# Chunks of a two-stage attention kernel: row scores at four equal distances, normalising products on GpSimd

### Which function is being tuned?

```python
q_l = q.reshape(b, h, m, l, dh).mean(axis=3)
k_l = k.reshape(b, h, m, l, dh).mean(axis=3)
attn1 = softmax(einsum('bhid,bhjd->bhij', q, k_l))
attn2 = softmax(einsum('bhid,bhjd->bhij', q_l, k_l))
attn3 = softmax(einsum('bhid,bhjd->bhij', q_l, k))
attn2_inv = _moore_penrose_pinv(attn2, 6)
out = attn1 @ (attn2_inv @ (attn3 @ v))
h = h + out.reshape(b, n, d) @ Wout + bout
...
# experts: 2048 rows, 8 experts, rank 64, two per row
order = jnp.argsort(flat_e, stable=True)
tok = order // top_k
h = gelu(xr @ w1A[e].T @ w1B[e]); ye = h @ w2A[e].T @ w2B[e]
y = zeros.at[tok].add(flat_w[order][:, None] * out)
```

### Which lines change?

The GpSimd program takes over `normalise`, chunk by chunk, and its scatters and gathers are cut in groups that stand between the products of two chunks. VectorE keeps the transposes and the reciprocals, and its own work in the third and fourth batch (`normalise_rows`, `sum_rows`) is halved and put in two places of a chunk. TensorE issues the row scores in another order: each has value or projection products on both sides.

```diff
@@ -678,12 +678,12 @@
                 products(pool, step, b, waiting)
                 assert count[0] == POOL_STEPS, count[0]
 
-            def place_rows():
-
-                pool.wait_ge(S["r_zero"], 16 * (BLOCKS * BLOCK * D // P // 1024))
-                for n in range(FT):
-                    if n % 4 == 0:
-                        pool.wait_ge(S["r_rows"], n // 4 + 1)
+            def place_rows(g):
+
+                if g == 0:
+                    pool.wait_ge(S["r_zero"], 16 * (BLOCKS * BLOCK * D // P // 1024))
+                pool.wait_ge(S["r_rows"], g + 1)
+                for n in range(4 * g, 4 * g + 4):
                     for k in range(2):
                         j = 2 * n + k
                         pool.indirect_dma_start(
@@ -710,31 +710,55 @@
                     pool.wait_ge(S["f_out"], 2 * (c - 1))
                 rows(w2b_s[c % 2], w2b, up_rows[:, c:c + 1], "f_w2b")
 
-            def fetch_sums():
-
-                for i in range(2):
-                    pool.wait_ge(S[f"f_stored{i}"], 8 * DUOS)
-                for g in range(CH):
-                    if g >= 3:
-                        pool.wait_ge(S["c_done"], g - 2)
-                    for i in range(4):
-                        j = 4 * g + i
-                        pool.indirect_dma_start(
-                            sum_y[g % 3][:, i, :], None,
-                            y_dram, bass.IndirectOffsetOnAxis(ap=place[:, j:j + 1], axis=0)).then_inc(S[f"c_y{g % 3}"], 16)
+            def fetch_sums(g):
+
+                if g >= 3:
+                    pool.wait_ge(S["c_done"], g - 2)
+                for i in range(4):
+                    j = 4 * g + i
+                    pool.indirect_dma_start(
+                        sum_y[g % 3][:, i, :], None,
+                        y_dram, bass.IndirectOffsetOnAxis(ap=place[:, j:j + 1], axis=0)).then_inc(S[f"c_y{g % 3}"], 16)
+
+            def normalise(b, kp, g, par, w):
+                cp = C9 * b + kp
+                if cp == 0 and g == 0:
+                    pool.wait_ge(S["r_zero"], 16 * (BLOCKS * BLOCK * D // P // 1024))
+                pool.wait_ge(S["rt_ready"], 2 * cp + g + 1)
+                pool.wait_ge(S["u_ready"], past(2 * cp + g + 1))
+                if g == 0:
+                    pool.wait_ge(S["out_ps"], past(2 * cp) if first(kp) else past(2 * cp - 2))
+                pool.tensor_tensor(o_sb[par][:, g, 0:w], r_all[:, g, 0:w], u_sb[:, par, g, 0:w], ALU.mult).then_inc(
+                    S["o_ready"], 1)
+
+            def chunk(b, k):
+
+                for g in range(2):
+                    normalise(b, k, g, k % 2, 512 if k < CH else P)
 
             pool.wait_ge(s_const, 16)
             pool.wait_ge(s_xin, 32)
             angles(pool, step, 1, rnd)
-            for b in range(1, NB):
-                tokens(b)
-            pool.wait_ge(S["r_place"], 1)
-            fetch_weights(0)
-            fetch_weights(1)
-            place_rows()
-            for c in range(2, DUOS):
-                fetch_weights(c)
-            fetch_sums()
+            for b in range(NB):
+                if b + 1 < NB:
+                    tokens(b + 1)
+                if b == NB - 2:
+                    pool.wait_ge(S["r_place"], 1)
+                    fetch_weights(0)
+                    fetch_weights(1)
+                if b == NB - 1:
+                    for c in range(2, DUOS):
+                        fetch_weights(c)
+                    for i in range(2):
+                        pool.wait_ge(S[f"f_stored{i}"], 8 * DUOS)
+                    for g in range(3):
+                        fetch_sums(g)
+                for k in range(C9):
+                    chunk(b, k)
+                    if b == NB - 2 and 2 <= k < 6:
+                        place_rows(k - 2)
+                    if b == NB - 1 and k + 3 < CH:
+                        fetch_sums(k + 3)
 
 
         @block.scalar
@@ -1174,20 +1198,11 @@
                 n = w // 32
                 if g == 0:
                     dve.wait_ge(S["rd_ready"], cp + 1)
+                if cp:
+                    dve.wait_ge(S["o_ready"], 2 * cp - 1 + g)
                 dve.transpose(r_all[:, g, 0:w].rearrange("p (n h d) -> p n h d", n=n, h=2),
                               rd[:, 0:n, 2 * g:2 * g + 2].rearrange("p n (h o) -> p n h o", o=1).to_broadcast(
                                   [P, n, 2, DH])).then_inc(S["rt_ready"], 1)
-
-            def normalise(b, kp, g, par, w):
-                cp = C9 * b + kp
-                if cp == 0 and g == 0:
-                    dve.wait_ge(S["r_zero"], 16 * (BLOCKS * BLOCK * D // P // 1024))
-                dve.wait_ge(S["rt_ready"], 2 * cp + g + 1)
-                dve.wait_ge(S["u_ready"], past(2 * cp + g + 1))
-                if g == 0:
-                    dve.wait_ge(S["out_ps"], past(2 * cp) if first(kp) else past(2 * cp - 2))
-                dve.tensor_tensor(o_sb[par][:, g, 0:w], r_all[:, g, 0:w], u_sb[:, par, g, 0:w], ALU.mult).then_inc(
-                    S["o_ready"], 1)
 
             def text_out(b):
                 cp = C9 * b + CH
@@ -1202,28 +1217,25 @@
                     row_max(b, k + 1, 1, False)
                 if prev:
                     turn_denominators(b, k - 1, 512)
+                    reciprocals(b, k - 1, 512)
                 else:
                     landmark_values(b, 1)
-                if prev:
-                    reciprocals(b, k - 1, 512)
                 if k + 1 < CH:
                     row_max(b, k + 1, 2, False)
                 if prev:
                     turn_reciprocals(b, k - 1, 0, 512)
                 else:
                     mixed_values(b, 1)
+                between(0)
                 if k + 1 < CH:
                     row_max(b, k + 1, 3, False)
                 if prev:
                     turn_reciprocals(b, k - 1, 1, 512)
-                    normalise(b, k - 1, 0, 1 - par, 512)
                 if k < CH:
                     max_rows(b, k + 1, P if k + 1 == CH else 512)
                 if k + 2 <= CH:
                     row_max(b, k + 2, 0, k + 2 == CH)
-                if prev:
-                    normalise(b, k - 1, 1, 1 - par, 512)
-                between()
+                between(1)
 
             routed = [0]
 
@@ -1292,31 +1304,34 @@
                 if g == 3:
                     ins.then_inc(S["r_var"], 1)
 
-            def normalise_rows(g):
-
-                if g == 0:
+            def normalise_rows(g, half):
+
+                if g == 0 and half == 0:
                     dve.wait_ge(S["r_sd"], 1)
                     rstep(dve.reciprocal(fsd[:, 1, :], fsd[:, 0, :]))
-                dve.wait_ge(S[f"r_x{g}"], 32)
-                for j in range(4):
+                if half == 0:
+                    dve.wait_ge(S[f"r_x{g}"], 32)
+                for j in range(2 * half, 2 * half + 2):
                     n = 4 * g + j
                     ins = dve.tensor_scalar(xd[g][:, j, :], xd[g][:, j, :], fmv[:, n, 0:1], fsd[:, 1, n:n + 1],
                                             ALU.subtract, ALU.mult)
-                ins.then_inc(S["r_rows"], 1)
-
-            def sum_rows(g):
-
-                dve.wait_ge(S[f"c_x{g % 3}"], 16 * (g // 3 + 1))
-                dve.wait_ge(S[f"c_y{g % 3}"], 64 * (g // 3 + 1))
-                for k in range(2):
-                    for j in range(2):
-                        row = sum_x[g % 3][:, j, :]
-                        ins = dve.scalar_tensor_tensor(out=row, in0=sum_y[g % 3][:, 2 * j + k, :],
-                                                       scalar=ew_s[:, 2 * g + j, k:k + 1], in1=row,
-                                                       op0=ALU.mult, op1=ALU.add)
-                    if k == 0:
-                        rstep(ins)
-                ins.then_inc(S["c_done"], 1)
+                if half == 1:
+                    ins.then_inc(S["r_rows"], 1)
+
+            def sum_rows(g, k):
+
+                if k == 0:
+                    dve.wait_ge(S[f"c_x{g % 3}"], 16 * (g // 3 + 1))
+                    dve.wait_ge(S[f"c_y{g % 3}"], 64 * (g // 3 + 1))
+                for j in range(2):
+                    row = sum_x[g % 3][:, j, :]
+                    ins = dve.scalar_tensor_tensor(out=row, in0=sum_y[g % 3][:, 2 * j + k, :],
+                                                   scalar=ew_s[:, 2 * g + j, k:k + 1], in1=row,
+                                                   op0=ALU.mult, op1=ALU.add)
+                if k == 0:
+                    rstep(ins)
+                else:
+                    ins.then_inc(S["c_done"], 1)
 
             def turned_rows(c):
                 if c:
@@ -1337,30 +1352,28 @@
                 setup_sequence(b)
                 landmarks(b, last)
                 numerators(b, 1)
-                own = {0: {2: [entry_counts]},
-                       1: {2: [entry_places], 3: [lambda: row_statistics(0)], 4: [lambda: row_statistics(1)],
```

(42 more changed lines are left out.)

### Where does the old version spend its time?

How to read it: one execution, slowest core, us unless ns; L and a number is a source line. 1 busy time by engine, 2 the same in 40 slices (tenths; PEclk the granted TensorE clock), 3 DMA queues, 4 the chain that set the end, 5 groups by cost and what they waited for, 6 DMA issues and landing times.

```text
span 1157.0 us, 23222 instructions
## 1 busy us (share of the span) xinstructions
PE 988.3 (85%) x10056; PEld 547.7 (47%) x10056; DVE 698.1 (60%) x1113; ACT 506.5 (44%) x831; POOL 244.3 (21%) x349
## 2 busy tenths in 40 slices
PE   3688888899887897899878988899999988898888
PEld 1456542345664432346554323455666565532335
DVE  7658545785486458774686367752322367637874
ACT  1123464454135564452244745544343313564543
POOL 5523000000550000002570003603454230002210
PEclk9569898999779999999699989999999989998999
DMA  8000000001200001003020002324675410002321
GB/s 329 5 1 2 2 1 1 37 37 56 84 2 2 2 1 37 37 38 121 1 93 2 1 1 100 128 82 156 210 226 196 140 55 2 2 1 64 119 101 78
DMA packets 27919, 73.89 MB, mean 64 GB/s; under 512 B 5285, under 2 KB 6569, under 8 KB 27690
## 3 DMA queue, kind: packets, MB, share of 16 engines
q1 hardware_dynamic: 19754, 48.29, 11.4%
q0 software_dynamic: 8064, 24.13, 6.5%
HBM read 36.22 MB, written 36.18 MB: 63 GB/s over the span
## 4 chain that ended last, share of the span: by engine, by line
PE 67%; DVE 22%; ACT 5%; issue 4%; DMA 1%; POOL 0%; SPq 0%; DVEq 0%; ACTq 0%
PE ps L1767 10%; DVE m3part L1080 8%; PE ps L1604 7%; PE ps L1747 5%; PE ps L1591 4%; PE ps L1751 4%; PE ps L1868 4%; PE ps L1884 4%; DVE arena L1153 3%; PE ps L1564 3%; ACT prob L793 3%; PE ps L1698 3%; PE ps L1730 2%; PE ps L1557 2%; PE ps L1765 2%
## 5 line engine op out<-in xcount | busy, mean ns | idle before, releaser
L1153 DVE TENSOR_REDUCE arena<-ps 128x16 bf16<-128x1024 f32 x132 | 160.1, 1213 | 73.7 <-PE ps L1698 59.1
L1080 DVE TENSOR_REDUCE m3part<-ps 128x2 f32<-128x1024 f32 x128 | 152.8, 1221 | 53.5 <-PE ps L1557 53.5
L835 ACT ACTIVATE prob<-ps 128x512 f32<-128x512 f32 (+1 forms) x288 | 147.5, 562 | 29.2 <-PE ps L1730 23.3
L793 ACT ACTIVATE prob<-ps 128x1024 f32<-128x1024 f32 x128 | 126.6, 1024 | 74.8 <-PE ps L1564 74.6
L1604 PE MATMUL ps<-arena 64*64 64x64 f32 x3840 | 141.1, 232 | 6.7 <-DVE arena L1120 3.0
L1604 PEld LDWEIGHTS ps<-arena 64*64 64x64 f32 x3840 | 130.1, 146 | 29.7 <-issue 15.2
L802 ACT ACTIVATE arena<-ps 128x512 f32<-128x512 f32 x96 | 56.9, 596 | 98.9 <-PE ps L1604 97.6
L458 POOL TENSOR_TENSOR arena<-xb,sb_const 128x512 f32<-128x512 f32 x7 | 7.7, 1097 | 403.3 <-DMA xb<-x 403.0
L1698 PE MATMUL ps<-g,coef_t 64*128 64x512 bf16 x256 | 50.6, 392 | 46.0 <-DVE arena L1153 40.6
L841 ACT ACTIVATE u_sb<-ps 128x512 f32<-128x512 f32 (+1 forms) x72 | 40.4, 561 | 111.2 <-PE ps L1751 111.2
L895 ACT ACTIVATE prob<-ps 128x512 f32<-128x512 f32 x96 | 52.0, 595 | 80.1 <-PE ps L1868 80.1
(11 more groups left out here) (291 smaller groups left out, 1508.8 us busy)
## 6 DMA issues: line engine op xcount, KB each, us to landing
out<-out_sb SPq DMA_DIRECT2D x32, 512.0 KB, 2.6
rows_dram<-o_even SPq DMA_DIRECT2D x12, 512.0 KB, 8.7
y_dram<-prob SPq DMA_DIRECT2D x12, 512.0 KB, 3.0
arena<-out SPq DMA_DIRECT2D x6, 512.0 KB, 5.8
ql_bd<-rows_dram SPq DMA_DIRECT2D x6, 512.0 KB, 5.1
kl_bd<-rows_dram SPq DMA_DIRECT2D x6, 512.0 KB, 5.2
arena<-out SPq DMA_DIRECT2D x8, 256.0 KB, 2.9
out<-arena SPq DMA_DIRECT2D x8, 256.0 KB, 2.0
```

Source lines behind the costliest of these rows:

```text
L793: act.activation(p3[:, a:a + 2, :].rearrange("p n (e c) -> p e n c", e=2), ps[:, bank:bank + 2, :].rearrange("p e (n c) -> p e n c", n=2), ...
L835: act.activation(p1[:, g, pp, 0:w], ps[:, 2 + pp % 2, 0:w], ACT.Exp).then_inc(S["p1_ready"], 1)
L1080: ins = dve.tensor_reduce(m3part[:, p:p + 2, u % CH], ps[:, bank:bank + 2, :], AX.X, ALU.max)
L1153: dve.tensor_reduce(halves[:, :, MAXROW:MAXROW + 8], ps[:, 0:2, :].rearrange("p a (h c) -> p a h c", c=LM), AX.X, ALU.max).then_inc(S["s1m ...
```

### How long did it take before?

| what | value |
|---|---|
| median of 3 runs | 1156.38 us (1153.85 to 1158.25) |
| the profiled execution | 1159.49 us, its span 1157.0 us |
| mean granted TensorE clock | 0.927 |
| TensorE busy | 988.3 us (85%) |
| VectorE busy | 698.1 us (60%) |
| ScalarE busy | 506.5 us (44%) |
| GpSimd busy | 244.3 us (21%) |
| chain that ended last | TensorE 67%, VectorE 22%, ScalarE 5%, issue 4%, DMA 1% |

### Did it help?

Faster: a run takes 0.57% less time than it did.

The changed kernel took 1149.45 us (median of 8 runs, 1144.74 to 1152.68), the kernel before 1156.81 us beside it (8 runs, 1151.39 to 1158.77): a ratio of 0.9943, 95% interval 0.9915 to 0.9971. It is faster by 7.4 us, where 18 were forecast; the time lies near the upper end of the range given. The two profiled executions lie further apart than the medians: 1159.49 us before, 1144.75 us after, spans of 1157.0 and 1142.2 us. Medians leave out two executions of one kernel, 1165.0 and 1167.8 us, that fell into a slower state of the chip at a lower clock.

What follows compares the result with a forecast made beforehand. TensorE was taken to set the pace in a full chunk, waiting once for a maximum. The terms summed as 1156 - 27 - 3 + 5 + 4 + 3, about 1138 us, range 1125 to 1152.

Steps and rivals of the forecast that it cites:

- chunk 0 of each batch: Chunk 0: row score 1 comes behind the landmark products, mixed values wait for its maximum; about 1.2 us a batch, 5 us lost.
- The wait in the steady chunk: Chunks 1 to 6 of each batch: TensorE's 1.11 us idle between row scores 0 and 1 goes, 24 times, 27 us gained.
- VectorE's own work, halved: Last two batches: VectorE's own work, halved and spread, costs a little less than before, say 3 us gained.
- The products on GpSimd: Moving them takes 0.59 to 0.67 us twice per chunk from VectorE, hardly on the path; it only guards the new distances.
- The scatters in the third batch: Third batch: scatters and two products take GpSimd some 12.7 us per chunk of 11, four chunks; 3 us lost before expert layer.
- The backlog: GpSimd in the third batch: some 5 us behind, nearly using up the slack; the last scatter ends later, before expert layer's first rows.
- The text tile at a batch's end: At each batch's end the text tile passes through a slower engine: about 1 us each, 4 us lost.

### Why the kernel gained less than forecast

The forecast was 1138 us, a gain of 18; the kernel took 1149.45 us, a gain of 7.4 by the medians. In what follows the row scores are the products of which VectorE takes the maxima, four a chunk; the transposes turn these maxima, at a chunk's end; and the mixed values are the small products of `mixed_values` in chunk 0.

**The main cause: chunk 0 of each batch.** The forecast said that chunk 0 loses 1.2 us a batch, 5 us in all, since row score 1 moves behind the landmark products and the mixed values wait for its maximum. That wait was right, and it measured 5.6 us more than before. The step that failed is that the forecast took it for the whole cost. Chunk 0 grew from 12.7 us to between 16.8 and 17.9, 18.5 us over the four batches, 13 more than the sum had. Two terms were missing. First, the fourth maximum then stood uncovered ahead of the transposes, as chunk 0 has no projection yet to put there: about 1.1 us a batch, 4.3 in all. Second, the granted clock of TensorE fell, to a mean of 0.80 over this chunk in the third batch and from 1.00 to 0.81, 0.90 and 0.80 in the others; the value products went at its lower level (1.2 GHz) and took 1.93 us in place of 1.06, and the same work kept TensorE busy for 8.3 us longer over the four batches.

That the new order of chunk 0 is the cause is shown: with chunk 0 alone put back in its old order the kernel took 1127.93 us, 21.5 us less than the changed one. Putting row scores 1 alone back, ahead of the landmark products, gave 1135.06 us, some 60 to 67% of the loss. What in the order lets the clock fall is not shown. In the third batch it fell at the start of the 1.67 us wait for the mixed values and not behind it, and with row scores 1 put back it fell at a wait of 0.45 us just the same.

**The wait in the steady chunk.** The forecast gave 27 us for the 1.11 us that TensorE idled ahead of row scores 1 in 24 chunks. That wait went away: a steady chunk of the first batch takes 10.40 us, not 11.48. From the end of chunk 1 to the end of chunk 7 the four batches need 26.7 us less. The total is as forecast in part by luck, for it is another sum: 1.11 us was read in the first batch alone, and steady chunks took 12.5, 12.1 and 12.5 us in the other three before. 11.7 us came in the second batch, where one chunk had taken 18.05 us before, at a mean granted clock of 0.81, and took 12.87 after; and only 3.1 us in the last.

**VectorE's own work, halved.** The forecast expected 3 us more from spreading the row normalisations and weighted sums over two places of a chunk in the last two batches. It cost time instead. The half ahead of the fourth maximum ran beside a GpSimd product, and two weighted sums took 1.86 us there, 0.92 elsewhere; TensorE waited 1.17 us in most chunks of the last batch. With that work whole at the chunk's end, and chunk 0 in the old order, the kernel took 1119.82 us; halved it took 1127.93. The two were measured at different times, and by their ratios to the kernel before, 0.9716 and 0.9764, the gain is 5.5 us, with intervals that overlap; the traces show 7.3 us of it between chunk 1 and chunk 7 of the last batch. That GpSimd is one side of it is shown by the kernel with the halves in place and the products on VectorE: its last batch had chunks of 10.83 us, not 11.54.

**The products on GpSimd.** The forecast held that they only guard the distances. Over the whole kernel nothing more can be told: with chunk 0 in order it takes 1127.93 us with them and 1128.45 without, and the move alone, in TensorE's old order, gave 1152.65 us, no difference from before. But two effects cancel there. In the first batch a steady chunk takes 10.40 us with the products on GpSimd and 10.71 with them on VectorE, where the copy of the maxima comes later; in the last batch it takes 11.54 and 10.83, for the reason above. With VectorE's work whole, the chunks of the last batch took 10.40 us with the products on GpSimd; the same with them on VectorE was not run. The price that the forecast named for VectorE, 0.59 to 0.67 us a product, read a mean that mixes in the small text tiles: a full product took 0.67 us.

**The scatters in the third batch.** Forecast: 12.7 us of GpSimd's time per chunk against a chunk of 11, and 3 us lost ahead of the expert layer's first rows. The trace shows 12.6 us from one pair of products to the next. The loss lay elsewhere: the projection waited for GpSimd three times, 4.7 us in all, while TensorE's wait for the scattered rows was 1.4 us before and after, and from its first product to its last the expert layer took 143.3 us in both. The backlog was right and the place was not.

**The text tile at a batch's end.** The forecast took 1 us a batch for the slower engine. The stretch got 1 us shorter in three batches and 1 us longer in the third, where 1.8 of the 4.7 us above fall: -2.0 us, not +4. The step was wrong in sign and small; why the three got shorter was not looked into.

### What carries over to other kernels?

An order that suits the steady loop must be written out once for the iterations at its edge, where the work that fills the gaps doesn't exist yet. A new wait of TensorE is not always paid at its own length alone: look at the granted clock around it, and price the products that follow at the lower level. Before work is moved to GpSimd or put beside it, look in the trace which VectorE operations will run in the same microseconds, and what each of them costs there.

### What did the runs show of the hardware that was not expected?

Some VectorE operations were slowed by a GpSimd product in the same microseconds, and others were not. The weighted sums of two 128x256 tiles in SBUF took 481 ns in the mean before and 728 ns after, while the maxima from PSUM went from 1213 to 1220 ns and the transposes from 696 to 698 ns. By groups, the changed kernel:

```profile
L1328 DVE SCALAR_TENSOR_TENSOR arena<-arena,ew_s 128x256 f32<-128x256 f32 x32 | 22.0, 728 | 0.0
...
L1316 DVE TENSOR_SCALAR ql_bd<-ql_bd,fmv,fsd 128x256 f32<-128x256 f32 x4 | 4.4, 1132 | 0.0
```

With the products back on VectorE the sums took 470 ns. Two inputs are not needed for it: the second line are row normalisations, which read one such tile, and these four took 1132 ns each in the mean, 409 before and 398 with the products on VectorE. The Trainium skill ("SBUF — State Buffer", section "SBUF: two separate sides") calls the port pair that VectorE and GpSimd share "an exclusive lock, not a bandwidth split", taken by a VectorE operation with two SBUF inputs against a GpSimd operation that reads SBUF. By that rule a pair of sums would wait for at most one product of GpSimd, 1.27 to 1.42 us here (an estimate); the trace agrees, with 1.86 us for a pair that takes 0.92 alone.

The clock of TensorE fell in chunk 0 without a long idle time. In the third batch of the changed kernel TensorE had idled 0.46 us, run 1.9 us of landmark products with 32 and 34 columns, and then one group of row scores and one of scores; the granted clock fell as the wait of 1.67 us began: 0.98 in the mean from 653.6 to 654.2 us, 0.50 from there to the wait's end at 656.0. With chunk 0 in its old order the wait at that place was 0.23 us and the clock stayed at 1.00. The length of the wait does not decide it: with row scores 1 alone put back the wait was 0.45 us in the third batch, and chunk 0 still had slow value products in two batches of four. The Trainium skill ("TensorE: Matmul & The Clock Gate", Part 1) says that the clock is set by how busy TensorE has been recently. The falls behind small products and waits go with that; which of the two counted these traces don't separate.
